# Splitting the gate scan around the bias sums, and a new tile for the bias

## What was changed

The bias scan no longer writes C but U, the tile that held the rounded travel; the logits read U. The travel scan of a unit moves from the start of the next slot to the end of the unit's own slot: its first half (columns 370 to 739) stands between the bias scan and the logits of the unit before, its second half behind the logits. ScalarE's rounding into U now waits for those logits instead of the guard. The number and sizes of the instructions stay the same.

```diff
--- before.py
+++ after.py
@@ -248,7 +248,7 @@
     HALVES = [slice(0, 2 * WP), slice(2 * WP, 4 * WP)]
     padded = lambda t: t[:, :].rearrange("p (t w) -> p t w", w=WP)
     gates = [padded(t) for t in m.gates]
-    C, wX, vX = (padded(t) for t in (m.C, m.wX, m.vX))
+    C, wX, vX, total = (padded(t) for t in (m.C, m.wX, m.vX, m.U))
     turns = m.X[:, :].rearrange("p (t w) -> p t w", w=TURNS * PTS)
     X = turns[:, :, TURNS * PTS - W:TURNS * PTS]
     zs = [t[:, :].rearrange("p (t w) -> p t w", w=ZW) for t in m.zs]
@@ -392,7 +392,7 @@
 
     def act_round(act, g):
 
-        ge(act, T_ready, g)
+        ge(act, logits_summed, g)
         for half in (1, 0):
             act.wait_ge(C_ready, 2 * g + 2 - half)
             act.activation(m.U[:, HALVES[half]], m.C[:, HALVES[half]], ACT.Copy, bias=MAGIC).then_inc(U_ready, 1)
@@ -469,16 +469,15 @@
         gp.tensor_tensor(vX[:, t, 0:W - 1], C[:, t, 1:W], T[:, t, 0:W - 1], ALU.subtract).then_inc(v_made, 1)
 
 
-    def dve_travel(dve, g, s):
-
-        dve.wait_ge(H_ready, (NB + 1) * (g + 1))
-        ge(dve, v_made, NB * g)
-        ge(dve, logits_summed, g)
-        ge(dve, covered, g)
-        for half in (1, 0):
-            cols = HALVES[half]
-            dve.tensor_tensor_scan(m.C[:, cols][:, ::-1], m.gates[s % 2][:, cols][:, ::-1], m.cap[:, cols][:, ::-1], 0.0,
-                                   ALU.add, ALU.max).then_inc(C_ready, 1)
+    def dve_travel(dve, g, s, half):
+
+        cols = HALVES[half]
+        if half:
+            dve.wait_ge(H_ready, (NB + 1) * (g + 1))
+            ge(dve, v_made, NB * g)
+            ge(dve, covered, g)
+        dve.tensor_tensor_scan(m.C[:, cols][:, ::-1], m.gates[s % 2][:, cols][:, ::-1], m.cap[:, cols][:, ::-1], 0.0,
+                               ALU.add, ALU.max).then_inc(C_ready, 1)
 
     def dve_covered(dve, g):
 
@@ -546,8 +545,8 @@
         dve.wait_ge(w_times_X, g + 1)
         dve.wait_ge(v_times_X, g + 1)
         dve.wait_ge(E0_set, g + 1)
-        dve.wait_ge(covered, g + 1)
-        dve.tensor_tensor_scan(m.C[:, ::-1], m.wX[:, ::-1], m.vX[:, ::-1], 0.0, ALU.add, ALU.add).then_inc(bias_ready, 1)
+        dve.wait_ge(T_ready, g + 1)
+        dve.tensor_tensor_scan(m.U[:, ::-1], m.wX[:, ::-1], m.vX[:, ::-1], 0.0, ALU.add, ALU.add).then_inc(bias_ready, 1)
 
     def dve_logits(dve, g, s):
 
@@ -555,7 +554,7 @@
         z = zs[s % 4]
         apart(dve, spare)
         for t in range(NB):
-            last = dve.tensor_tensor_reduce(z[:, t, EX:ZW], z[:, t, EX:ZW], C[:, t, 0:W], 1.0, LOWEST, ALU.add, ALU.max,
+            last = dve.tensor_tensor_reduce(z[:, t, EX:ZW], z[:, t, EX:ZW], total[:, t, 0:W], 1.0, LOWEST, ALU.add, ALU.max,
                                             m.zmax[:, t:t + 1])
         last.then_inc(logits_summed, 1)
 
@@ -737,8 +736,6 @@
                 if mid:
                     dve_move(dve, mid[0], bit)
             before = unit(it, s, g, 2)
-            if mid:
-                dve_travel(dve, *mid)
             if before:
                 dve_row_top(dve, *before)
             if mid:
@@ -767,7 +764,12 @@
             if mid:
                 dve_products(dve, mid[0])
                 dve_bias(dve, mid[0])
+            if front:
+                dve_travel(dve, *front, 1)
+            if mid:
                 dve_logits(dve, *mid)
+            if front:
+                dve_travel(dve, *front, 0)
         run(dve, slot)
 
     @blk.sync
```

## What the kernel has to compute

```python
G = sigmoid(sim)                       # sim = q k^T / 8
P = flip(cumsum(flip(G, -1), -1), -1)  # the "travel": sum of the gates from key j to the last
P = minimum(P, 63)
E = q @ pos_emb                        # 64 values per row
w = P - floor(P)
bias = w * E[ceil(P)] + (1 - w) * E[floor(P)]
attn = softmax(sim + bias)             # then attn @ v
```

## Where the time went without the edit

| | |
|---|---|
| time, median of 3 | 3154.23 us |
| profiled execution | 3163.17 us, span 3161.5 us |
| TensorE busy (modelled) | 2900.5 us, 92% |
| VectorE busy | 2745.8 us, 87% |
| ScalarE busy | 2166.6 us, 69% |
| GpSimd busy | 684.0 us, 22% |
| granted clock, whole span | 0.977 |

### Profiler output for the unedited kernel

The page is one execution under the profiler, slowest core; times in us unless marked ns, Lnnn a source line. Parts: engine busy times, 40 slices in busy tenths (PEclk is TensorE's granted clock), DMA queues, the critical chain, the costliest instruction groups (busy, mean ns, idle before and its releaser), DMA issues. The chain is left out here.

```text
span 3161.5 us, 47416 instructions
## 1 busy us (share of the span) xinstructions
PE 2900.5 (92%) x11698; PEld 1738.2 (55%) x11698; DVE 2745.8 (87%) x5564; ACT 2166.6 (69%) x4246; POOL 684.0 (22%) x1160
## 2 busy tenths in 40 slices
PE   4599999999999999999999999999999998499998
PEld 4355555555555555555555555555555554255554
DVE  5499999999999999999999999999999999166666
ACT  2377777877777777777777777777777777233332
POOL 0022222222222222222212222222222222133332
PEclk8699999999999999999999999999999999799999
DMA  3322222222222222222222222222222220245442
GB/s 127 98 61 52 53 52 52 53 66 53 53 53 53 53 53 53 66 54 53 53 53 53 53 53 66 52 48 52 51 52 53 53 47 7 55 106 107 105 109 61
DMA packets 183268, 193.22 MB, mean 61 GB/s; under 512 B 20696, under 2 KB 123232, under 8 KB 181984
## 3 DMA queue, kind: packets, MB, share of 16 engines
q1 hardware_dynamic: 181472, 186.12, 24.9%
q0 software_dynamic: 1536, 4.20, 0.3%
HBM read 63.89 MB, written 25.69 MB: 28 GB/s over the span
## 5 line engine op out<-in xcount | busy, mean ns | idle before, releaser
L373 PE MATMUL n_pO<-n_pr,n_va 128*65 128x512 f32 x2048 | 1056.8, 598 | 28.4 <-ACT n_oraw L457 18.3
L451 ACT ACTIVATE n_pr<-n_pT 128x512 f32<-128x512 f32 x1024 | 614.0, 600 | 321.1 <-PE n_pT L359 256.1
L336 PE MATMUL n_pS<-n_ks,n_qs 128*128 128x512 f32 x2048 | 602.0, 416 | 96.0 <-DVE n_fmax L497 59.7
L466 POOL TENSOR_TENSOR n_wX<-n_T,n_C 128x184 f32<-128x184 f32 x512 | 280.9, 549 | 1845.3 <-DVE n_T L504 1411.7
L355 PE MATMUL n_pT<-n_qs,n_ks 128*128 128x512 f32 x1024 | 514.3, 583 | 0.0
L336 PEld LDWEIGHTS n_pS<-n_ks,n_qs 128*128 128x128 f32 x2048 | 359.5, 191 | 192.9 <-issue 137.4
L364 PEld LDWEIGHTS n_pT<-ident,n_zs 128*128 128x128 f32 x2048 | 249.3, 141 | 352.8 <-issue 352.1
L521 DVE COPY_PREDICATED n_X<-n_low_bits,n_X 128x720 f32<-128x720 uint8 (+2 forms) x384 | 416.5, 1085 | 18.8 <-issue 1.0
L373 PEld LDWEIGHTS n_pO<-n_pr,n_va 128*65 128x65 f32 x2048 | 265.0, 137 | 220.5 <-issue 93.0
L521 DVE COPY_PREDICATED n_X<-n_high_bits,n_X 128x608 f32<-128x608 uint8 (+2 forms) x384 | 369.9, 963 | 14.4 <-ACT n_X L411 12.7
L494 DVE TENSOR_REDUCE n_fmax<-n_pS 128x1 f32<-128x512 f32 x512 | 346.6, 677 | 12.1 <-PE n_pS L336 12.0
(11 more groups left out here) (133 smaller groups left out, 3754.1 us busy)
## 6 DMA issues: line engine op xcount, KB each, us to landing
n_ks<-n_hi SPq DMA_DIRECT2D x256, 128.0 KB, 2.4
n_ks<-n_lo SPq DMA_DIRECT2D x256, 128.0 KB, 2.4
n_qs<-n_hi SPq DMA_DIRECT2D x128, 128.0 KB, 2.3
n_qs<-n_lo SPq DMA_DIRECT2D x128, 128.0 KB, 2.4
attnT_scratch<-n_oraw SPq DMA_DIRECT2D x128, 128.0 KB
aT<-attnT_scratch SPq DMA_DIRECT2D x32, 512.0 KB, 4.6
rc<-recip_scratch SPq DMA_DIRECT2D x64, 256.0 KB, 9.1
n_wd<-in_L_attn_Wkv_dram SPq DMA_DIRECT2D x64, 128.0 KB, 2.4
```

The costliest lines, as they stand in the source:

```text
L336: last = pe.matmul(m.pS[(s * NB + t) % 2][:, half * 512:half * 512 + 512], m.qs[pp][h][:, part * IW + t * 128:part * IW + (t + 1) * 128], ...
L373: pe.matmul(m.pO[0:DH + 1, 0:IW], m.va[pp][:, c, h, :], m.pr[c % RING][:, 0:IW], start=(c == 0), stop=(c == CHUNKS - 1)).then_inc(pv_done, 1)
L451: act.activation(m.pr[c % RING][:, 0:IW], m.pT[c % 2][:, 0:IW], ACT.Exp).then_inc(exp_done, 1)
L466: gp.tensor_tensor(wX[:, t, 0:W], T[:, t, :], C[:, t, 0:W], ALU.subtract).then_inc(w_made, 1)
```

## A guess before measuring

The prediction took VectorE to set the pace, TensorE hardly less loaded. Closing 0.39 us per unit over 128 units saves 50 us (3104 us); 0.32 us net, 41 us, gives 3113 us, between 3098 and 3138.

## Measured

Faster: a run takes 1.5% less time than it did.

The changed kernel takes 3109.45 us (median of 5 runs, 3105.77 to 3112.62) against 3157.54 us for the kernel before on the same chip (5 runs, 3152.92 to 3161.07): a ratio of 0.9846, 95% interval 0.9835 to 0.9857, or 48 us less. The profiled span is 3110.2 us, at a granted clock of 0.979 over the whole span (0.977 before).

The account below looks back on a forecast made before the run.

Parts of the forecast that it names:

- its sum: On VectorE, gaps of 0.19 us before the logits and 0.20 us before the travel scan close: 50 us over 128 units.
- its deduction: Not all of VectorE's 0.39 us per unit arrives, as TensorE has waits that stay: 0.32 us net, 41 us.
- The main cause: VectorE's two waits per unit for its own last instruction, before the logits and before the travel scan, both close.
- The other step: The gates are finished about 5 us before the bias scan ends, so an earlier travel scan doesn't wait for them.
- The guard's distance: ScalarE's rounding keeps its last half behind the second half scan, so the guard stays about 0.6 us from that scan.
- TensorE's other waits: TensorE idles 0.94 us per unit, 0.25 for VectorE's maxima; waits for transfers, output copy and shifted scores stay.
- The way to a slower kernel: TensorE's granted clock falls from 1.00 to 0.95 under denser work, giving about 3168 us; chance of slower 0.05.

## Looking back

### Why the forecast time held although its sum and its deduction missed

**The main cause, as forecast.** In each unit VectorE twice waited until its own last instruction had completed: the logits for the bias scan, the travel scan for the logits, since it overwrote what they read. The change fills the first wait with half a travel scan and makes the second needless by a tile of its own. The idle time ahead of the travel scan fell from 27.9 to 0.2 us, the wait of the logits for the bias scan from 25.5 to 0.2 us. 48 us went, to 3109.45 us, within the forecast range of 3098 to 3138 us and near its likeliest value of 3113 us (a saving of 41 us). With both waits put back into the changed order the kernel took 3136.67 us and gave up half of the gain. The other half goes with three more waits in front of the travel scan, long satisfied, which alone cost 17 us in the kernel before, and with a cheaper wait behind the bias scan (1.83 against 1.89 us to the start of the next instruction, some 8 us). With the half scan moved behind the logits again it took 3130.5 us: the tile alone is worth about 32 us, the split another 17 us. The other step, that the gates are there in time for the earlier scan, held: in the kernel before they ended 4.6 us ahead of the bias scan's end in the mean, and the travel scan now waits for them 0.2 us in all.

**The sum was too small.** The forecast took the idle time that the profile shows ahead of the two instructions, 0.19 + 0.20 us per unit, for the whole saving: 50 us. The start to start distances shrank by 0.61 us per unit, from 4.96 to 4.35 us in the mean, or 78 us. In the records, instructions that follow without a wait start about 0.08 us before the one ahead ends, and the idle times leave that out. And the wait of the travel scan was more than one wait: with three satisfied waits taken away from it, in the kernel before, the time fell to 3145.13 us from 3160.01 us while the wait for the logits stayed. The Trainium skill, page "VectorE: DVE Perf Modes", section "The DRAIN you can't avoid", reports a chain of copies that took the same time with a semaphore after each as with one at the end; the page's section "Rules for kernel authors" advises to cut the number of operations and not of semaphores. Here the measurement disagrees and decides: with the same operations, two completion waits cost 24 us.

**The guard's distance did not stay.** The guard is VectorE's guarded rounding into T, which needs ScalarE's rounding of the travel. The forecast said that this rounding keeps its last half behind the second half scan, so that the guard keeps its distance. In the mean over about 100 units the rounding ended 0.85 us after the second half scan in place of 0.62 us. The mean distance from the first small operation to the guard grew from 0.81 to 0.98 us, 22 us over 128 units, and the wait for ScalarE's table copy from 12.7 to 21.5 us. Together that is 31 us, and 78 - 31 = 47 us is the measured gain. The step left out that ScalarE, too, has an order: the rounding stands behind ScalarE's shift of the logits, its reading of new scores and an exponential that waits for TensorE's transposes of the shifted logits. While VectorE was slower, ScalarE's rounding waited for the scan (77.5 us in all); afterwards it waited only 12.0 us for the scan and 25.1 us for the logits, and its place in ScalarE's order counted. With half of the shift left out the guard's distance went back to 0.85 us and the kernel took 3094.4 us. The table copy is late by another way: with the shift halved VectorE still waited 21.0 us for it, with 4 of 16 score matmuls per unit left out 12.9 us.

**TensorE's other waits were the wrong place to look.** The forecast took 9 us off because TensorE's other waits stay and only a small part of them is for VectorE. In fact TensorE's wait for VectorE's maxima fell from 59.7 to 21.6 us, and none of its other large waits grew. The saving was given back at VectorE's two waits for ScalarE, in which TensorE's work has a part: with 4 of 16 score matmuls per unit left out the kernel took 3092.26 us. The sum was 28 us too small and the deduction 20 us too small (9 against 78 - 49 = 29 us), and the two misses nearly cancelled. That the time came within 4 us of the forecast is luck to that extent; what the forecast had right is which waits go.

**The way to a slower kernel did not come.** The forecast named a lower clock of TensorE as the way to a loss. The granted clock stayed at 1.00 in the stretch from 1100 to 1500 us, with TensorE busy for 386.3 instead of 381.2 us.

**Open.** The runs don't say by which of TensorE's results the guard and the table copy come sooner when TensorE has less to do, which of the three waits taken away costs how much, nor whether ScalarE or TensorE would hold the pace first if VectorE were faster still.

### What to carry to other kernels

Price a wait of an engine for its own result from start to start of its neighbours, not by the idle time that the profile shows; fill it with an instruction that depends on neither, and keep waits that an earlier instruction has already met away from it. Expect the saving to arrive in full only until the next engine in the unit's loop is late: look for what stands ahead, in that engine's own order, of the instruction that the faster engine needs. Before moving an instruction that releases another engine, look at what that engine will then run beside.

### What the runs showed of the hardware that was not expected

Satisfied waits at an instruction aren't free once it also has to wait for a completion: the travel scan started 0.28 us after the last accumulator read of the logits with four waits in front of it, 0.12 us after it with the wait for the logits alone (in the order of before and in the changed one), and at the same time as it without the wait for the logits, whether the three others stood in front of it (changed tile, scan not split) or none did (the changed kernel). So the three satisfied waits cost 0.16 us beside a completion wait and nothing without one; why is not shown.

VectorE and GpSimd slow each other. When the guard was moved one maximum later, VectorE's bit operations on 736 columns, now beside GpSimd's fractions, took 0.84 us in place of 0.53 us on a unit's timeline (0.81 against 0.54 us in the mean), and GpSimd was busy for 770.7 us in place of 684.3 us with the same work; the kernel became 41 us slower than the changed one although the wait that the move was to remove had gone. The Trainium skill, page "SBUF — State Buffer", section "Who interferes with whom", says that VectorE and GpSimd share a pair of ports, which an operation of the bit operation's kind can take in a two-port mode, so that the later one blocks until the first is done. The trace agrees, at 0.31 us per bit operation: in one unit instructions of the two engines end in turn, at 1514.42 (GpSimd), 1514.82 (VectorE), 1515.19 (GpSimd) and 1515.58 us (VectorE), and in 193 of the 200 bit operations between 400 and 2400 us a GpSimd instruction ended while the bit operation was in its record, which then went on for another 0.38 to 0.44 us, as if the work had only begun there. The maxima, which read from PSUM, took the same 0.68 us with GpSimd running beside them.
